# Graph network kernel: the output stage works in the turned layout, with sums scaled at the convolution's eviction

### What is the reference?

```python
def _L1_gnn_ref(feature, src, dst, W_self, W_inter):
    ...
    h = feature * (out_deg ** (-0.5))[:, None]
    h_self = jax.ops.segment_sum(h[src], dst, num_segments=n)
    m_inter = h[src] * feature[dst]
    h_inter = jax.ops.segment_sum(m_inter, dst, num_segments=n)
    rst = h_self @ W_self + h_inter @ W_inter
    rst = rst * (in_deg ** (-0.5))[:, None]
    rst = rst + feature @ W_self
    return rst
...
h = jnp.maximum(_layernorm(x, axis=-1), 0.0)
x = x + _L1_gnn_ref(h, src, dst, L1_gnn_W_self, L1_gnn_W_inter)
```

### Which lines change?

The convolution's eviction becomes two activations per block, one for each 128 columns, each with a node's scale per partition. The output stage loads the scaled sums, transposes them and h, evicts h alone, and forms product and sum on VectorE from the transposed sums in PSUM and the transposed h in SBUF. GpSimd has no part in the stage any more. ScalarE's eviction lags one group instead of two, VectorE's result one group instead of three, and now comes behind the product and sum.

```diff
...
                         act.wait_ge(stored[a], 16 * (s // (AR // 2)))
                     act.wait_ge(grouped, act.snap(final[b % 16] & (2 * TILES - 1)))
                     act.sem_inc(held, 1)
-                    act.activation(acc[:, b % AR, :], banks[:, b % BR, 0:WIDE], ACT.Copy).then_inc(acc_ready, 1)
+                    rows = P if s < NG else NR
+                    for c in range(2):
+                        last = act.activation(acc[0:rows, b % AR, c * P:(c + 1) * P],
+                                              banks[0:rows, b % BR, c * P:(c + 1) * P], ACT.Copy,
+                                              scale=k["in_deg"][0:rows, 2 * b + c:2 * b + c + 1])
+                    last.then_inc(acc_ready, 1)
                     act.wait_ge(acc_ready, b + 1)
                     act.activation(banks[:, b % BR, 0:WIDE], zeros[:, :], ACT.Copy).then_inc(banks_clear, 1)
                     if b % 2:
-                        rows, to = ((P, k["sums"][s * 512:s * 512 + 512, :]) if s < NG
-                                    else (NR, k["sums"][P * NT:N, :]))
+                        to = k["sums"][s * 512:s * 512 + 512, :] if s < NG else k["sums"][P * NT:N, :]
                         act.dma_start(to.rearrange("(p t) d -> p (t d)", p=rows),
                                       acc[0:rows, 2 * a:2 * a + 2, :].rearrange("p a n -> p (a n)"))\
                             .then_inc(stored[a], 16)
...

         R = RING
         x2 = sb("x2", [P, R, 4, D])
-        total = sb("total", [P, R, 4, D])
         hs = sb("hs", [P, R, 4, D])
         h = sb("h", [P, R, 4, D])
-        plus = total
-        times = sb("times", [P, R, 4, D])
-        bothT = sb("bothT", [P, R, 2, 512])
+        hT = sb("hT", [P, 2, 512])
+        plusT = sb("plusT", [P, R, 512])
+        timesT = sb("timesT", [P, R, 512])
         res = sb("res", [P, R, 4, D])
         x_landed = [sem(f"x_landed{i}") for i in range(R)]
-        sums_landed = [sem(f"sums_landed{i}") for i in range(R)]
+        hs_landed = [sem(f"hs_landed{i}") for i in range(R)]
         stored = [sem(f"stored{i}") for i in range(R)]
...
-        bank_plus, bank_times, bank_out = k["bank"][0:2], k["bank"][2:4], k["bank"][4:6]
+        bank_hs, bank_h, bank_out = k["bank"][0:2], k["bank"][2:4], k["bank"][4:6]

         with nc.Block() as block:
             @block.sync
...
                 def load(s):
                     free = s.ago(R)
                     if s.had(R):
-
-                        sp.wait_ge(plus_turned, free)
-                        sp.wait_ge(times_ready, free)
-                    sp.dma_start(total[0:s.rows, s.slot, 0:s.tiles, :], node_rows(k["sums"], s))\
-                        .then_inc(sums_landed[s.slot], 16)
+                        sp.wait_ge(hs_turned, free)
+                    sp.dma_start(hs[0:s.rows, s.slot, 0:s.tiles, :], node_rows(k["sums"], s))\
+                        .then_inc(hs_landed[s.slot], 16)
                     if s.kept:
                         return
                     if s.had(R):
...
                 walk(sp, NG, RING, [(0, load), (5, store)], NODE_SIZES, KEPT)
                 wait_stored(sp, stored)

-            @block.gpsimd
-            def _(pool):
-                def add_rows(s):
-                    r, n = s.rows, s.tiles
-                    pool.wait_ge(hs_ready, s.done)
-                    pool.wait_ge(h_ready, s.done)
-                    pool.tensor_tensor(plus[0:r, s.slot, 0:n, :], hs[0:r, s.slot, 0:n, :],
-                                       h[0:r, s.slot, 0:n, :], ALU.add).then_inc(plus_ready, 1)
-
-                walk(pool, NG, RING, [(0, add_rows)], NODE_SIZES)
-
             @block.scalar
             def _(act):
                 def norm(s):
                     r, n = s.rows, s.tiles
-                    free = s.ago(R)
                     if not s.kept:
                         act.wait_ge(x_landed[s.slot], s.moved())
                     if s.had(R):
-                        act.wait_ge(plus_ready, free)
-                        act.wait_ge(times_ready, free)
+                        act.wait_ge(h_turned, s.ago(R))
                     act.sem_inc(held, 1)
                     of = resident_rows(k, s) if s.kept else x2[0:r, s.slot, 0:n, :]
                     for j in range(n):
...

                 def evacuate(s):
                     w = s.width
-                    free = s.ago(R)
-                    for c, (bank, turned, ready) in enumerate(((bank_plus, plus_turned, plusT_ready),
-                                                               (bank_times, times_turned, timesT_ready))):
-                        act.wait_ge(turned, s.done)
-                        if s.had(R) and c == 0:
-                            act.wait_ge(product_ready, free)
-                        act.activation(bothT[:, s.slot, c, 0:w], bank[s.bank][:, 0:w], ACT.Copy)\
-                            .then_inc(ready, 1)
-
-                walk(act, NG, RING, [(0, norm), (2, evacuate)], NODE_SIZES, KEPT)
+                    act.wait_ge(h_turned, s.done)
+                    if s.had(2):
+                        act.wait_ge(plus_ready, s.ago(2))
+                    act.activation(hT[:, s.bank, 0:w], bank_h[s.bank][:, 0:w], ACT.Copy).then_inc(hT_ready, 1)
+
+                walk(act, NG, RING, [(0, norm), (1, evacuate)], NODE_SIZES, KEPT)

             @block.vector
             def _(dve):
-                def scale_sums(s):
-                    r, n = s.rows, s.tiles
-                    full, free = s.landed(), s.ago(R)
-                    dve.wait_ge(sums_landed[s.slot], full)
-                    dve.tensor_tensor(hs[0:r, s.slot, 0:n, :], total[0:r, s.slot, 0:n, :],
-                                      spread(cols(k["in_deg"], s, 4), D), ALU.mult).then_inc(hs_ready, 1)
-                    dve.wait_ge(h_ready, s.done)
-                    dve.wait_ge(hs_ready, s.done)
+                def combine(s):
+                    w = s.width
+                    dve.wait_ge(hs_turned, s.done)
+                    dve.wait_ge(hT_ready, s.done)
                     if s.had(R):
-                        dve.wait_ge(times_turned, free)
-                    dve.tensor_tensor(times[0:r, s.slot, 0:n, :], hs[0:r, s.slot, 0:n, :],
-                                      h[0:r, s.slot, 0:n, :], ALU.mult).then_inc(times_ready, 1)
+                        dve.wait_ge(product_ready, s.ago(R))
+                    dve.tensor_tensor(timesT[:, s.slot, 0:w], bank_hs[s.bank][:, 0:w], hT[:, s.bank, 0:w],
+                                      ALU.mult).then_inc(times_ready, 1)
+                    dve.tensor_tensor(plusT[:, s.slot, 0:w], bank_hs[s.bank][:, 0:w], hT[:, s.bank, 0:w],
+                                      ALU.add).then_inc(plus_ready, 1)

                 def result(s):
                     r, n = s.rows, s.tiles
...
                                       bank_out[s.bank][0:r, 0:n * D].rearrange("p (t f) -> p t f", t=n),
                                       of, ALU.add).then_inc(res_ready, 1)

-                walk(dve, NG, RING, [(3, result), (0, scale_sums)], NODE_SIZES, KEPT)
+                walk(dve, NG, RING, [(0, combine), (1, result)], NODE_SIZES, KEPT)

             @block.tensor
             def _(pe):
                 def turn(s):
                     r = s.rows
-                    free = s.ago(2)
-                    for rows, bank, ready, turned, read in (
-                            (times, bank_times, times_ready, times_turned, timesT_ready),
-                            (plus, bank_plus, plus_ready, plus_turned, plusT_ready)):
-                        pe.wait_ge(ready, s.done)
-                        if s.had(2):
-
-                            pe.wait_ge(read, free)
-                        for j in range(s.tiles):
-                            last = pe.transpose(bank[s.bank][:, j * r:(j + 1) * r],
-                                                rows[0:r, s.slot, j, :], k["ident"][0:r, 0:r])
-                        last.then_inc(turned, 1)
+                    pe.wait_ge(h_ready, s.done)
+                    if s.had(2):
+
+                        pe.wait_ge(hT_ready, s.ago(2))
+                    for j in range(s.tiles):
+                        last = pe.transpose(bank_h[s.bank][:, j * r:(j + 1) * r],
+                                            h[0:r, s.slot, j, :], k["ident"][0:r, 0:r])
+                    last.then_inc(h_turned, 1)
+                    pe.wait_ge(hs_landed[s.slot], s.landed())
+                    if s.had(2):
+
+                        pe.wait_ge(plus_ready, s.ago(2))
+                    for j in range(s.tiles):
+                        last = pe.transpose(bank_hs[s.bank][:, j * r:(j + 1) * r],
+                                            hs[0:r, s.slot, j, :], k["ident"][0:r, 0:r])
+                    last.then_inc(hs_turned, 1)

                 def product(s):
                     r = s.rows
-                    free = s.ago(2)
```

(25 more changed lines are left out.)

### What did one profiled run look like?

How to read it: one execution, slowest core, us unless ns; L and a number is a source line. 1 busy time by engine, 2 the same in 40 slices (tenths; PEclk the granted TensorE clock), 3 DMA queues, 4 the chain that set the end, 5 groups by cost and what they waited for, 6 DMA issues and landing times. The chain is left out here.

```text
span 3573.2 us, 65261 instructions
## 1 busy us (share of the span) xinstructions
PE 2430.9 (68%) x13325; PEld 1840.4 (52%) x13325; DVE 2487.9 (70%) x9840; ACT 1912.7 (54%) x5706; POOL 2381.8 (67%) x2165
## 2 busy tenths in 40 slices
PE   4566666666666666666665679995334777888898
PEld 3454455554454554454543544442222656777888
DVE  9666666666666766666676866667886445567998
ACT  0455555555555555555554534446996012456887
POOL 0577777777777777777774567775732777774343
PEclk9888888888888888888887989997555799899999
DMA  8344444444444444444446940354696223444576
GB/s 336 71 90 91 89 84 89 89 90 90 89 89 89 90 90 88 88 88 88 90 91 205 395 186 7 116 154 148 211 368 247 65 86 101 124 142 141 176 251 222
DMA packets 316341, 486.39 MB, mean 136 GB/s; under 512 B 61962, under 2 KB 138922, under 8 KB 312726
## 3 DMA queue, kind: packets, MB, share of 16 engines
q1 hardware_dynamic: 193364, 350.90, 29.0%
q0 software_dynamic: 106336, 106.13, 17.5%
q10 hardware_dynamic: 16354, 26.27, 2.0%
HBM read 278.83 MB, written 204.24 MB: 135 GB/s over the span
## 5 line engine op out<-in xcount | busy, mean ns | idle before, releaser
L694 POOL DMA_INDIRECT rows_in<-in_x_dram,ends x782 | 767.7, 982 | 345.4 <-issue 237.0
L700 POOL DMA_INDIRECT table<-group,target x391 | 632.7, 1618 | 158.5 <-issue 116.2
L1786 PE MATMUL bank<-e_g,e_hot 128*128 x2344 | 392.4, 319 | 127.0 <-DVE e_hot L1747 114.6
L1657 POOL DMA_INDIRECT order<-pair,order_at x391 | 374.5, 958 | 154.1 <-issue 130.4
L1727 POOL DMA_INDIRECT e_g<-g,e_order x391 | 375.2, 960 | 121.8 <-issue 107.9
L1786 PEld LDWEIGHTS bank<-e_g,e_hot 128*128 128x128 f32 x2344 | 336.6, 212 | 183.0 <-issue 165.9
L1747 DVE TENSOR_SCALAR e_hot<-e_wide,e_key,block_base 128x256 f32<-128x256 f32 x586 | 264.3, 452 | 238.9 <-PE bank L1786 96.5
L956 ACT ACTIVATE h<-rows_in,negmean 128x128 f32<-128x128 f32 (+1 forms) x782 | 249.8, 390 | 292.4 <-DVE negmean L747 291.9
L1080 PE MATMUL bank<-message,same 128*128 128x144 f32 (+1 forms) x782 | 186.8, 374 | 242.6 <-DVE message L812 123.4
L1063 PE MATMUL bank<-Wkv,hT 128*128 128x256 f32 (+1 forms) x782 | 295.2, 464 | 77.3 <-ACT hT L983 77.3
L1099 PE MATMUL bank<-base_high,ident_h 128*128 128x196 f16 x391 | 114.0, 292 | 321.3 <-DVE chosen L839 314.5
(11 more groups left out here) (231 smaller groups left out, 7172.5 us busy)
## 6 DMA issues: line engine op xcount, KB each, us to landing
table<-a_zeros SPq DMA_DIRECT2D x26, 1084.5 KB
b_acc<-table SPq DMA_DIRECT2D x97, 288.0 KB
attr<-in_edge_attr_dram SPq DMA_DIRECT2D x195, 128.0 KB
xn<-in_x_dram SPq DMA_DIRECT2D x97, 256.0 KB
h_nodes<-hn SPq DMA_DIRECT2D x97, 256.0 KB
b_h<-h_nodes SPq DMA_DIRECT2D x97, 256.0 KB
d_xg<-in_x_dram SPq DMA_DIRECT2D x97, 256.0 KB
g<-d_g SPq DMA_DIRECT2D x97, 256.0 KB, 4.0
```

The costliest lines, as they stand in the source:

```text
L694: pool.indirect_dma_start(rows_in[0:s.rows, s.slot, j, end, :], None, x, bass.IndirectOffsetOnAxis(ends[0:s.rows, 2 * s.index + j, end:end ...
L700: pool.indirect_dma_start(table, bass.IndirectOffsetOnAxis(target[0:s.rows, 2 * s.index + j:2 * s.index + j + 1], 0), group[0:s.rows, s.sl ...
L1657: pool.indirect_dma_start(k["order"], bass.IndirectOffsetOnAxis(k["order_at"][0:r, t:t + 1], 0), k["pair"][0:r, t, :], None).then_inc(stor ...
L1786: last = pe.matmul(spans[:, bass.ds(bank + 4 * c, 4), :].rearrange("p a n -> p (a n)"), hot[:, i % HR, c * P:(c + 1) * P], rows, start=Fal ...
```

### How long did it take before?

| | |
|---|---|
| median of 3 runs | 3574.16 us (3570.21 to 3574.67) |
| the profiled execution's own time | 3574.94 us |
| its span | 3573.2 us |
| busy: TensorE, VectorE, ScalarE, GpSimd | 2430.9, 2487.9, 1912.7, 2381.8 us |
| output stage | from about 3254 us to the end |

### What happened to the run time?

Change in run time: -1.3%.

The changed kernel takes 3524.57 us (median of 4 runs, 3524.26 to 3525.37), the kernel before 3573.17 us beside it: a ratio of 0.9865, with a 95% interval of 0.9848 to 0.9882.

A forecast was written before the change was run, and what follows sets the result against it. Output stage bound by VectorE before, TensorE after: 98 groups x (3.13 - 2.67) = 45 us saved, less 5 us for semaphores and DMA queue, less 2 us in the convolution; 3536 us predicted, range 3526 to 3551.

The forecast's parts named there:

- 5 us taken off for semaphores and a fuller DMA queue: Output stage: 5 us subtracted from the forecast saving of 45 us, for semaphores and a fuller DMA queue.
- a time per group before of 3.13 us: Output stage before: VectorE's product 1769 ns, scaling 678 ns and result 683 ns, together 3.13 us per group of four tiles.
- VectorE is the limit before, the product is long beside GpSimd's sum: Output stage before: VectorE scarcely idles; its product, starting beside GpSimd's sum, takes 2.6 times as long as the result.
- VectorE falls to 2.05 us, ScalarE to 2.2, and TensorE takes over at 2.67 us: Output stage after, per group: VectorE needs 2.05 us, ScalarE 2.2, TensorE about 2.67, so TensorE becomes the limit.
- The operands are ready in time with one group between turning and multiplying: Output stage after: eviction, product and sum take about 2 us of a 2.7 us period, so TensorE's operands should be ready.
- 2 us for the longer eviction in the convolution: Convolution: one more ScalarE instruction per block, about 0.39 us, charged as 2 us in all, at the stage's tail.
- The feared 76 us: Convolution: if bank clearing gates it, 0.39 us on all 196 blocks adds 76 us, giving 3610 us; chance of slower 0.04.

### Why was the prediction right in its mechanism and wrong in its sum?

The forecast was 3536 us, some 38 less than before, in a range from 3526 to 3551; the kernel took 3524.6 us, 48.6 less, and lies 1.4 us below the range. The change of the limit from VectorE to TensorE was foreseen. What failed is the sum: 5 us taken off for semaphores and a fuller DMA queue, of which TensorE's timeline shows nothing, and a time per group before of 3.13 us, which was 3.16.

The main cause: before, VectorE set the pace of the output stage, because its product of two SBUF tiles waited in every group for GpSimd's sum, which had started 0.01 to 0.12 us earlier: 1.8 us where 0.69 would do. Now VectorE is under TensorE, which runs without a gap at 2.66 us per group against 3.16 us before. Two runs show that it is this and not the layout. With the sum alone moved from GpSimd to VectorE, the product took 692 ns on the same SBUF tiles and the kernel 3526.8 us. With the scaling alone moved to the convolution's eviction, which also ends the common start of sum and product, it took 3528.1 us. Before, it was 3572.7 us beside them, and the whole change takes 3524.6. The parts of the change therefore don't add up; each alone brings VectorE under TensorE, and what lies below that is not paid out.

A GpSimd sum put beside the changed kernel's product left that at 0.69 us and the time at 3526.2 us. So it is the second SBUF operand that meets GpSimd. Nor does it take common tiles: in the run with the scaling alone moved, a product took 1.79 us beside the sum of the next group, in other buffers. The Trainium skill's page "SBUF — State Buffer", section "Who interferes with whom", says that a VectorE instruction with two SBUF inputs contends with a GpSimd instruction that reads SBUF, and one with at most one, outside VectorE's two-port modes, does not. The runs agree in both halves: 1.8 against 0.69 us.

Point by point:

- **VectorE is the limit before, the product is long beside GpSimd's sum.** Right, as above. It was left open whether GpSimd's absence or the operand in PSUM would make the product short; either does: 692 ns without GpSimd, 0.69 us with the operand in PSUM beside a GpSimd sum.
- **VectorE falls to 2.05 us, ScalarE to 2.2, and TensorE takes over at 2.67 us.** Right: 2.66 us, with TensorE busy for 135.00 of 135 us, and per group VectorE busy for 2.0 us and ScalarE for 2.15. With four of TensorE's eight products left out, the group fell to 2.0 us with x in SBUF, where ScalarE then was the limit, and to about 2.45 us with x from DRAM at a DMA share of 0.93. The next limits were thus 0.66 and 0.2 us away.
- **The operands are ready in time with one group between turning and multiplying.** Right: the chain of waits of the changed kernel, 3400 to 3500 us, holds no instruction of another engine.
- **3.13 us per group before.** This term was too small: it was the sum of VectorE's three mean durations in the stretch with x from DRAM. First to last product is 3.16 us per group over the whole stage. By the starts of the results, the 42 groups with x in SBUF took 131.5 / 41 = 3.21 us and the others 169.6 / 55 = 3.08 us. So the stage gave 98 x (3.16 - 2.66) = 49 us, not 45. Why the groups without a load ran slower was not tried and stays open; four of their results come after a pause of 0.26 to 0.28 us that ends in no event of another engine, a multiple of six groups apart, which is one turn of the kernel's loop. After the change both kinds run at 2.66 us.
- **5 us off for semaphores and a fuller DMA queue.** This step failed: nothing of it was paid. TensorE shows no idle time from 3260 to 3515 us, and ScalarE waited 0.6 us in all for x, though the DMA share rose from 0.74 to 0.89. With its operands one group ahead, TensorE paid for neither here. The 5 us and the 4 us of the term above make up 9 of the 10 us by which the forecast was short, and put the time under the range.
- **2 us for the longer eviction in the convolution.** Not refuted, and not to be read from single profiles: the stage began at 3253.0 us before and 3254.7 after, but between 3247.8 and 3257.8 over the six kernels profiled; the latest of these had the old eviction and the earliest the new one. The two copies take 0.63 us where one took 0.38, and ScalarE waited for TensorE for 299 of the 504 us from 2750 to 3254. The feared 76 us did not come.
- **What the rest of the change adds.** Small. In the profiles the stage takes 265.9 us after the whole change, 272.5 with the scaling alone moved and 274.4 with the sum alone moved; in both, ScalarE waited 6 us or more for x from DRAM, against 0.6 us. The earlier result frees the buffer of x sooner, and there is one eviction less; whether either of the two does it was not tried, and the medians differ by 2 to 4 us only.

### What carries over to other kernels?

When an elementwise operation takes far longer than another of its shape, look at what GpSimd does in that time, and at which of the two starts first: a sum put there to relieve VectorE can cost VectorE more than doing it itself (here 1.1 us against 0.68), and an operand in PSUM avoided the meeting. Take the period of a stage from first to last start of one line over the whole stage, not from a sum of mean durations in one part of it. Once another engine runs without a gap and its operands come a group early, price the change by that engine's pace alone, and expect that several ways under it are worth the same.

### What was not expected of the hardware?

A blocked instruction doesn't show as a wait. The product's record begins at once and grows, so the wait is booked as VectorE's busy time; its sign is the end, 0.54 to 0.56 us behind the end of GpSimd's sum, whether the record is 0.85, 1.52 or 1.81 us long. It goes both ways: in the run with the scaling alone moved, 37 products that started first took 0.68 us, and the sums of the next group behind them grew from 1.27 to as much as 1.77 us. In the kernel before, GpSimd's sum started first in all 98 groups, by 0.01 to 0.12 us, and VectorE did the waiting; letting the product start first there was not tried.

The records of VectorE and ScalarE also overlap: results of 0.69 us are followed 0.61 us later by the next instruction, and four norms and two evictions, 4 x 0.48 + 2 x 0.58 = 3.1 us by their means and 2.7 us by their merged records, came round in 2.51 us (3446.10 to 3448.61 in the run with the sum on VectorE). Mean durations added up give an upper bound for the time that an engine needs, its waits apart.
